# A first stage split by heads and interleaved with the start of the second, with unread matmuls in TensorE's waits

**Trace summary.** The page is one execution under the profiler, slowest core; times in us unless marked ns, Lnnn a source line. Parts: engine busy times, 40 slices in busy tenths (PEclk is TensorE's granted clock), DMA queues, the critical chain, the costliest instruction groups (busy, mean ns, idle before and its releaser), DMA issues.

```text
span 395.7 us, 9033 instructions
## 1 busy us (share of the span) xinstructions
PE 369.5 (93%) x2404; PEld 302.6 (76%) x2404; DVE 336.7 (85%) x1226; ACT 273.5 (69%) x1040; POOL 264.3 (67%) x293
## 2 busy tenths in 40 slices
PE   4999985578999999999999999999999999999995
PEld 2688851366788888888888888888888888878874
DVE  2677756876599999999999999999999999998640
ACT  2455545234488888888888887788788888877663
POOL 3977607883567777777777777777777777786000
PEclk9999995555599999999999999999999999999999
DMA  6600000000000000000000000000000000000000
GB/s 173 241 2 0 3 0 0 2 0 1 0 9 7 8 10 7 9 8 9 10 12 9 7 9 7 8 10 7 9 8 9 8 8 8 7 11 12 9 8 13
DMA packets 7584, 6.74 MB, mean 17 GB/s; under 512 B 880, under 2 KB 6256, under 8 KB 7536
## 3 DMA queue, kind: packets, MB, share of 16 engines
q1 hardware_dynamic: 7536, 6.19, 5.2%
HBM read 4.09 MB, written 2.10 MB: 16 GB/s over the span
## 4 chain that ended last, share of the span: by engine, by line
DVE 50%; issue 14%; PE 13%; ACT 1%; POOL 1%; DVEq 1%
DVE kvs L939 13%; PE bank L372 12%; DVE att L948 7%; DVE mem L997 5%; DVE h L1017 4%; DVE rden L931 4%; DVE bank L1002 3%; DVE bank L1009 3%; DVE kvs L917 3%; DVE bank L899 2%; PE bank L514 1%; DVE bank L923 1%; DVE bank L971 1%; POOL qc L329 1%; DVE res L988 1%
## 5 line engine op out<-in xcount | busy, mean ns | idle before, releaser
L329 POOL TENSOR_TENSOR qc<-kvs,qn 128x512 f32<-128x512 f32 x64 | 81.4, 1272 | 19.5 <-DVE kvs L939 15.2
L372 PEld LDWEIGHTS bank<-h,gwh 128*128 128x128 f32 x512 | 72.7, 201 | 20.8 <-DVE h L1017 17.9
L317 POOL TENSOR_TENSOR kv<-kv,qkv 128x512 f32<-128x512 f32 x64 | 81.0, 1268 | 3.3 <-DVE kvs L939 0.8
L939 DVE TENSOR_TENSOR_SCAN kvs<-bank,kv 128x256 f32<-128x256 f32 x128 | 81.4, 659 | 0.5 <-POOL qc L329 0.5
L372 PE MATMUL bank<-h,gwh 128*128 128x32 f32 x512 | 76.5, 274 | 4.7 <-DVE h L1017 4.6
L709 ACT ACTIVATE hid<-bank,gw 128x128 f32<-128x128 f32 x256 | 76.3, 372 | 1.6 <-PE bank L372 1.5
L372 PE MATMUL bank<-w,h 128*128 128x512 f32 x128 | 73.0, 653 | 0.0
L372 PE MATMUL bank<-w,hsq 128*128 128x128 f32 x512 | 71.2, 282 | 1.8 <-ACT hsq L717 1.8
L735 ACT ACTIVATE gt<-bank 128x64 f32<-128x64 f32 x128 | 30.2, 236 | 50.9 <-PE bank L372 49.9
L372 PEld LDWEIGHTS bank<-w,hsq 128*128 128x128 f32 x512 | 62.2, 191 | 3.4 <-ACT hsq L717 2.9
L372 PE MATMUL bank<-h,whw 128*128 128x64 f32 x256 | 52.6, 289 | 0.0
(11 more groups left out here) (112 smaller groups left out, 704.6 us busy)
## 6 DMA issues: line engine op xcount, KB each, us to landing
XT<-in_x_t_dram SPq DMA_DIRECT2D x8, 256.0 KB, 5.6
out_dram<-res SPq DMA_DIRECT2D x32, 64.0 KB
w<-in_w_dram SPq DMA_DIRECT2D x2, 512.0 KB, 5.1
aw<-in_aw_dram SPq DMA_DIRECT2D x1, 192.0 KB, 5.5
gwx<-in_gw_dram SPq DMA_DIRECT2D x1, 128.0 KB, 4.6
gwh<-in_gw_dram SPq DMA_DIRECT2D x1, 128.0 KB, 4.2
cwk<-in_cwk_dram SPq DMA_DIRECT2D x1, 64.0 KB, 1.9
cwv<-in_cwv_dram SPq DMA_DIRECT2D x1, 64.0 KB, 2.0
```

What stands on the lines that cost most here:

```text
L317: pool.tensor_tensor(kv[:, a * D:b * D, :].rearrange("p (d e) h -> p d e h", d=D // 2), kv[:, D * D + a:D * D + b, :].unsqueeze(2).broadca ...
L329: pool.tensor_tensor(qc[:, a:b, :, :], kvs[:, a * D:b * D, :].rearrange("p (d e) h -> p d e h", d=D // 2), qn[:, p, a:b, :].unsqueeze(2).b ...
L372: return pe.matmul(dst, w, rhs, start=start, stop=True, skip_group_check=True)
L939: dve.tensor_tensor_scan(flat(kvs[:, a:b, :]), scan_mask, flat(kv[:, a:b, :]), 0.0, ALU.mult, ALU.add).then_inc(kv_sum, 1)
```

**Old kernel.**

| | us |
|---|---|
| median of 3 runs | 396.55 (395.02 to 399.93) |
| the profiled execution, its time | 397.36 |
| its span | 395.7 |
| its mean granted clock | 0.939 |
| TensorE busy | 369.5 (93%) |
| VectorE busy | 336.7 (85%) |
| ScalarE busy | 273.5 (69%) |
| GpSimd busy | 264.3 (67%) |

**Computes.**

```python
# x: (32, 128, 128), cond: (32, 128), all float32
q = (x @ Wq + bq)        # to (b, H*s, hd), H = 16, hd = 8: row n = head * 128 + position
scores = softmax(q . keys of cond, over the 16 keys)         # (b, 2048, 16)
context = scores . values of cond                            # (b, 2048, 8)
context = context.transpose(0, 2, 1).reshape(b, 128, 128)    # <- rows n laid along the columns
c = context @ Wo + bo
q, k, v = c @ aWq, c @ aWk, c @ aWv                          # second attention
q = softmax(q per head); k = elu(k) + 1
a = q . (cumsum over heads of k v^T) / (cumsum over heads of k)
x = x + a @ aWo + abo
for t in range(128):     # gated recurrence over the positions, h starts as cond
    z, o = sigmoid([x_t, h] @ w_W + w_b)
    h = o * h + (1 - o) * tanh(x_t @ wx + bx + z * (h @ wh + bh))
out = x + mixture of the best 2 of 8 experts of h (w1, relu squared, w2)
```

**Modification.**

- **Units** are four batches by eight heads (`QUADS` = 8 groups, two halves). Units 0 to 7 are heads 0 to 7 of all batches, units 8 to 15 heads 8 to 15. Key blocks are kept for all batches (`kbd` of 32), made four batches by eight heads at a time, and all queries (`qT`) stay too. `q_of` runs once a unit in the first half and not in the second.
- **Units 8 to 15** (but for the scores of 8) move into the `ramp()` of TensorE, ScalarE and VectorE, between the operations of tiles 0 to 3. `qkv_of` of tiles 0 and 1 waits for `c_sb` 8, of tile 2 for 16.
- **Transfers**: keys' and queries' weights and the first x go to ScalarE's queue; the joint matrix's inputs (`aw`, `cwoT`, 256 KB) go ahead of the rest of x on SyncE's.
- **Joint matrix**: formed before the first scores, its bias right after them. VectorE's scan mask shares the bias' bank and waits for its copy.
- **Unread matmuls**: `fill(n, bank)` writes 256 columns of products that nothing reads, 34 of them: 24 before the first `gates_x`, 7 in tile 0 and 3 in tile 1. The three priming ones go. TensorE's tiles 0 to 2 are written out, its pipeline loop starts at 3.
- **Small ones**: `whw` and the first `h2` move from VectorE to GpSimd; `head_max` drops a wait, `query_sum` gains one.

The diff, cut:

```diff
-        KV = [(condT[:, :], cond_t), (cols[:, :], cols_d), (cwk[:, :], cwk_d), (cwv[:, :], cwv_d)]
+        KV = [(condT[:, :], cond_t), (cols[:, :], cols_d), (cwv[:, :], cwv_d)]
+        KEYS = [(cwk[:, :], cwk_d)]
+        KV_ALL = 16 * (len(KV) + len(KEYS))
         Q = [(cwq[:, :], cwq_d)]
-        LATE = [(aw[:, :], aw_d), (cwoT[:, :], cwo_t), (awo[:, :], awo_d), (gwx[:, :], gw_d[0:C, :]), (gwh[:, :], gw_d[C:2 * C, :]),
+        JOINT = [(aw[:, :], aw_d), (cwoT[:, :], cwo_t)]
+        LATE = [(awo[:, :], awo_d), (gwx[:, :], gw_d[0:C, :]), (gwh[:, :], gw_d[C:2 * C, :]),
...
+        def key_blocks(engine, b, n, half):
+
+            a, z = half * HALF, (half + 1) * HALF
+            return engine.tensor_tensor(kbd[:, b:b + n, a:z, :],
+                                        m_head[:, a:z].unsqueeze(1).unsqueeze(3).broadcast_to([P, n, HALF, H]),
+                                        kr[:, :, b:b + n].rearrange("p g b -> p b g").unsqueeze(2)
+                                        .broadcast_to([P, n, HALF, H]), ALU.mult)
+
+        def scores_bank(u):
+
+            return Z if u % 2 else QKV if u < QUADS else MEM
+
+        def probs_bank(u):
+
+            return TR if u >= QUADS or u % 2 else MEM
+
+        def context_bank(u):
+
+            return OUT if u >= QUADS else ATT if u % 2 else HID
...
-            load_x(0)
-            for dst, src in Q:
-                sp.dma_start(dst, src).then_inc(w_q, 16)
+            for dst, src in JOINT:
+                sp.dma_start(dst, src).then_inc(w_joint, 16)
...
+            pool.wait_ge(kr_sb, 2)
+            key_blocks(pool, GROUP, GROUP, 0).then_inc(kbd_ok, 1)
             pool.wait_ge(vr_sb, 1)
             value_blocks(0)
-            pool.wait_ge(kr_sb, 2)
-            for u in range(2, PAIRS):
-                key_pair(u)
-                value_blocks(u - 1)
-            value_blocks(PAIRS - 1)
-
-            pool.wait_ge(w_kv, 16 * len(KV))
+            for g in range(2, QUADS):
+                key_blocks(pool, GROUP * g, GROUP, 0).then_inc(kbd_ok, 1)
+                value_blocks(g - 1)
+            value_blocks(QUADS - 1)
+            pool.wait_ge(w_kv, KV_ALL)
...
+            pool.tensor_copy(h2[:, 1, STEPS - 1, :, 1], condT[:, :]).then_inc(h_init, 1)
+            for g in range(QUADS):
+                key_blocks(pool, GROUP * g, GROUP, 1).then_inc(kbd_ok, 1)
+                if g == 0:
+                    pool.wait_ge(w_late, LATE_ALL)
+                    pool.tensor_scalar(whw[:, :], whw_raw[:, :], 0.5, None, ALU.mult).then_inc(h_init, 1)
...
             pe.wait_ge(w_q, 16 * len(Q))
-            q_of(0)
+            pe.wait_ge(x_in[0], 16)
+            mm(bank[7][:, 0:2 * P], cwq[:, :], XT[:, 0:2, :].rearrange("p b s -> p (b s)"))
             pe.wait_ge(consts, 1)
             pe.wait_ge(kvm, 1)
             mm(keys_early, rep_d[:, :], kmask[:, :, 0:EARLY]).then_inc(kr_ps, 1)
+            mm(bank[7][:, 2 * P:4 * P], cwq[:, :], XT[:, 2:4, :].rearrange("p b s -> p (b s)")).then_inc(q_ps, 1)
             pe.wait_ge(kvm, 2)
             mm(bank[3][:, 0:D * B], rep_h[:, :], vmask[:, :, :].rearrange("p d b -> p (d b)")).then_inc(vr_ps, 1)
+            pe.wait_ge(w_joint, 16 * len(JOINT))
+            mm(HID[:, 0:3 * P], cwoT[:, :], aw[:, :]).then_inc(awc_ps, 1)
...
+                half, g = u // QUADS, u % QUADS
+                pe.wait_ge(q_sb, g + 1)
                 if u == 0:
-                    pe.wait_ge(kbd0_ok, 2)
-                else:
-                    pe.wait_ge(kbd_ok, 2 * u)
+                    pe.wait_ge(kbd0_ok, 1)
+                pe.wait_ge(kbd_ok, u + 1)
                 at_least(pe, s_sub, u - 1)
-                for i in range(2):
-                    j = 2 * (u % 2) + i
-                    last = mm(bank[u % 2][:, i * H * H:(i + 1) * H * H], qT[:, u // 2 % 2, j * P:(j + 1) * P],
-                              kbd[:, j, :, :].rearrange("p h g -> p (h g)"))
+                if u == QUADS:
+                    pe.wait_ge(pT_sb, QUADS - 1)
+                for j in range(GROUP):
+                    last = mm(scores_bank(u)[:, j * P:(j + 1) * P], qT[:, g, j * P:(j + 1) * P],
+                              kbd[:, GROUP * g + j, half * HALF:(half + 1) * HALF, :].rearrange("p h g -> p (h g)"), start=j == 0)
                 last.then_inc(s_ps, 1)
...
             pe.wait_ge(ident_ok, 1)
-            for u in range(PAIRS):
-                if u + 1 < PAIRS:
-                    scores(u + 1)
-                if u % 2 == 0 and u // 2 + 1 < B // GROUP:
-                    q_of(u // 2 + 1)
+            q_of(1)
+            mm(DV[:, 0:3 * P], bco.broadcast_to([P, P]), aw[:, :]).then_inc(awc_ps, 1)
+            for u in range(QUADS):
+                scores(u + 1)
+                if u + 2 < QUADS:
+                    q_of(u + 2)
                 probs_T(u)
                 if u:
                     context(u - 1)
-                if u == PAIRS - 4:
-                    pe.wait_ge(w_late, LATE_ALL)
-                    mm(bank[6][:, 0:3 * P], cwoT[:, :], aw[:, :]).then_inc(awc_ps, 1)
-                if u == PAIRS - 2:
-                    pe.wait_ge(awc_sb, 1)
-                    mm(bank[6][:, 0:3 * P], bco.broadcast_to([P, P]), aw[:, :]).then_inc(awc_ps, 1)
-            pe.wait_ge(s_sub, PAIRS - 1)
-            mm(Z[:, :], w1[:, 0, :], w1[:, 0:4, :].rearrange("p e d -> p (e d)")).then_inc(prime_z, 1)
-            pe.wait_ge(pT_sb, PAIRS - 1)
-            mm(MEM[:, :], w1[:, 0, :], w1[:, 0:4, :].rearrange("p e d -> p (e d)")).then_inc(prime_m, 1)
-            pe.wait_ge(c_sb, PAIRS - 1)
-            mm(QKV[:, :], w1[:, 0, :], w1[:, 0:4, :].rearrange("p e d -> p (e d)")).then_inc(prime_q, 1)
-            context(PAIRS - 1)
+            context(QUADS - 1)
             pe.wait_ge(consts, 2)
-            pe.wait_ge(c_sb, PAIRS)
+            pe.wait_ge(w_late, LATE_ALL)
...
+            def fill(n, unread):
+
+                for _ in range(n):
+                    mm(unread[:, 0:2 * P], w1[:, 0, :], w1[:, 0:2, :].rearrange("p e d -> p (e d)"))
...
             def ramp():
+                scores(9)
                 qkv_of(0)
+                probs_T(8)
+                scores(10)
+                scores(11)
+                context(8)
+                probs_T(9)
                 qkv_of(1)
+                context(9)
+                probs_T(10)
+                fill(2, HID)
+                context(10)
+                probs_T(11)
+                fill(2, HID)
+                context(11)
+                scores(12)
+                scores(13)
+                fill(1, HID)
+                scores(14)
+                probs_T(12)
+                fill(2, HID)
+                context(12)
+                scores(15)
+                probs_T(13)
+                fill(2, HID)
+                context(13)
+                probs_T(14)
+                fill(2, HID)
+                context(14)
+                probs_T(15)
+                att_T(0)
+                fill(2, HID)
+                context(15)
+                fill(2, HID)
                 qkv_of(2)
+                fill(3, HID)
                 qkv_of(3)
-                att_T(0)
+                fill(2, HID)
                 project_out(0)
+                fill(4, HID)
                 gates_x(0, 0)
+                memory_x(0, 0)
+                step_gates(0, 0, 0)
+                step_memory(0, 0, 0)
+                fill(1, HID)
+                qkv_of(4)
+                fill(1, HID)
+                step_gates(0, 0, 1)
+                x_rows(0, 0)
...
+                att_T(1)
+                fill(1, HID)
+                step_gates(0, 0, 2)
+                step_memory(0, 0, 2)
+                project_out(1)
+                fill(3, HID)
+                step_gates(0, 0, 3)
+                step_memory(0, 0, 3)
+                fill(1, HID)
+                gates_x(1, 1)
...
+                att_T(2)
+                fill(2, OUT)
+                step_gates(1, 1, 2)
+                step_memory(1, 1, 2)
+                fill(1, OUT)
...
+            for dst, src in KEYS:
+                act.dma_start(dst, src).then_inc(w_kv, 16)
+            for dst, src in Q:
+                act.dma_start(dst, src).then_inc(w_q, 16)
+            act.dma_start(XT[:, 0:GROUP, :], x_t[:, 0:GROUP, :]).then_inc(x_in[0], 16)
...
+            act.wait_ge(awc_ps, 1)
+            act.activation(awc[:, :], HID[:, 0:3 * P], ACT.Copy).then_inc(awc_sb, 1)
+            group_q(1)
+            act.wait_ge(awc_ps, 2)
+            act.activation(qkvb[:, :], DV[:, 0:3 * P], ACT.Copy).then_inc(awc_sb, 1)
+            for u in range(QUADS):
+                exps(u)
+                if u + 2 < QUADS:
+                    group_q(u + 2)
+                probs_out(u)
...
                 qkv_bias(0)
-                gates_bias(0)
+                exps(8)
                 qkv_out(0, 0)
+                exp_qk(0, 0)
+                probs_out(8)
+                exps(9)
                 qkv_bias(1)
```

(88 more changed lines are left out.)

196 lines of the change are left out of this document (103 added, 93 removed).

**Forecast.** It took TensorE to bound stage one, a chain through all engines the ramp, VectorE the later tiles. First step 4.1 earlier plus 10.3 in eleven steps, 14.4 off 397.36, gave 383.0; median 0.8 lower, 382 us; range 375 to 393.

**Effect.** Faster: a run takes 2.8% less time than it did.

| | before | changed |
|---|---|---|
| median | 395.81 us (395.02 to 399.93, 4 runs) | 385.06 us (384.73 to 386.46, 4 runs) |
| ratio, 95% interval | | 0.9715 (0.9642 to 0.9788) |
| profiled execution, span | 397.36, 395.7 | 384.91, 383.2 |
| mean granted clock | 0.939 | 0.999 |
| first scores | 10.47 | 10.63 |

The medians lie 10.8 us apart (2.7%), the profiled executions 12.5. All executions of the changed kernel stand at 0.998 to 1.000 and within 1.7 us. The mean clock doesn't tell all: in another group of 11 executions of the kernel before, two with the same mean of 0.947 took 394.26 and 396.75 us.

The account below looks back on a forecast made before the run.

Parts of the forecast that it names:

- the likeliest case: Whole kernel: clock stays at full speed and the ramp runs as laid out; 382 us, own range 378 to 385, chance 0.52.
- Clock kept, eleven steps at VectorE's pace: Eleven recurrence steps after the first: at full clock they take 25.4 us instead of 35.73, 10.3 gained.
- Start: Up to the first scores (time T): reordered products and transfers bring them from 10.47 to about 9.6, gain 0.9 us.
- The bound given, 10.5: Start of the kernel: latest time laid for the first scores, if the input is late.
- First half: Units 0 to 7, from first scores at T: 3.05 us a unit with queries, last normalisation ending at T + 28.5 = 38.1.
- Ramp: First half's end to first recurrence step: VectorE's work 32.3 us plus waits 3.5, first step at 73.9 against 78.03.
- TensorE's free time: In the ramp: TensorE's work, unread matmuls included, sums to 29.5 of 35.8 us.
- rival C: Clock falls as the ramp starts and stays down, TensorE sets the ramp; 416 us or more, chance 0.10.
- Rival A: Ramp not shorter: cross waits of 7.6 instead of 3.5 us put the first step at 78; 386 us, chance 0.17.
- Rival D: Better: clock rises early (T = 8.8), no ramp waits, first step 69.6, steps at 2.08 us; 376 us, chance 0.07.
- Rival B: Clock falls once in the ramp and returns, some 13 us at half clock costing 6.5; 388.5 us, chance 0.14.
- At nothing: Items costed at zero, among them two small weight operations moved to GpSimd among its key blocks, 0.6 us, hidden.

**Why the prediction was right, point by point.**

The forecast was 382 us, range 375 to 393, and the likeliest case (clock kept, ramp as laid) is the one that came, at the edge of its own range of 378 to 385. The measured median is 3 us above the forecast. Its gain of 14.4 us compares with 12.5 between the profiled executions; between the medians it is 10.8, and the execution profiled before had a mean clock of 0.939, the lowest seen.

- **Clock kept, eleven steps at VectorE's pace**: 10.3 forecast, 10.05 measured (35.73 to 25.68). Right, mechanism and size. That the unread matmuls do it, and not the overlap, was argued then and is shown by the kernel without them.
- **Start, 0.9 of the 4.1**: this is the term that failed. First scores were laid at 9.6 and came at 10.63, 0.16 later than before. The key product did move ahead, but only by a little (the keys' copy at 8.33 for 8.38, forecast at 7.1): the first product waited for value weights that landed 1.57 us later than before, behind x and the query weights of the second queue, and the joint product filled what was left. The bound given, 10.5, was just passed, and for a cause near the one named there (transfers delaying the inputs); but the kernel with one queue took the delay away and started no earlier, so the joint product and the query weights bind the start as well. That the joint weights delayed the inputs, which the forecast named for a start after 10.5, is not shown. A gain of 0.3 from issue time was counted; the one-queue kernel, which does without it, starts its scores at 10.60, so nothing of it shows.
- **First half**: T + 28.5 forecast for its last normalisation, T + 29.4 measured (40.04 less 10.63). The unit is 3.09 us and not 3.05. The rest is the second unit: its scores started at T + 4.02, because its key blocks wait for the second key copy, and the third scores at T + 6.8, for T + 5.95 forecast. The run with eight early keys takes part of that out.
- **Ramp**: 35.8 forecast, 35.34 measured, by two errors that cancel, which is luck. VectorE's busy time is 30.12 us, not 32.3 (the durations there add up to 32.7, but neighbours overlap in the trace, so a sum of durations overstates), and its idle time is 5.2, not 3.5; 2.8 of it are three waits for contexts that stand behind other work on TensorE, of which I had found two.
- **TensorE's free time**: the 29.5 of 35.8 us were wrong. The rows after show 33.68 of 35.34, and the kernel with twice as many that some 3 us are free, where 6.3 were counted. The spacing of starts was the wrong measure here, since it leaves out TensorE's waits for weights and hand-overs; it did not enter the time, only rival C's price, which by the rows would be higher.
- **Rival A** (ramp not shorter) did not come: VectorE was idle 1.7 us more than forecast, and the rival needed 4.1. Its sign, waits of VectorE over 4 us, was nearly there: those put down to TensorE and ScalarE come to 3.9. **Rival D** (clock up early, no waits, short steps) did not come either; its first scores and its idle time are both refuted by the rows above. **Rival B and C** (the clock falls) did not come with 34 unread matmuls. That the clock can fall there is real, since it came at once when ten were gone (+6.3 us, for B's 6.5) and when all were (+10.2). What B says of the way back was a misreading: it put 13 us at half clock, but the earlier trace rows show only the last 12 us of a low stretch that began near 61, and without the ten some 17 us ran low. C, a low clock through the whole ramp with the unread matmuls in it, no run shows.
- **At nothing**: GpSimd's key blocks ended at 39.6 and tile 0's keys started at 43.19, so they were hidden as said.

What stays open: what sets the rise and the fall exactly, the first rise (before 10.47 in one execution, at about 14 or later in two others) among them. The same 1.30 us of work in 2 held the clock in one execution and lost it in another.

**What to carry to other kernels.**

Look at the granted clock by slice before anything else: here the restructuring alone brought some 2 us, not told apart from nothing, and 3 to 4 once the clock held, and holding the clock alone, with work that nobody reads, brought 6 or more. At the start go by the durations of matmuls, not by that row. Put such work in every wait of TensorE between two dense stages, not only in the first, and stop when the stretch's busy time nears its length: the next ones cost most of their price (10.1 us of 14.6 here). A wait that is taken off a chain is worth what the engine that sets the pace was idle for it, no more.

**What the runs showed of the hardware.**

- A transfer issued on a second queue can delay those of the first: value weights of 64 KB, issued at 1.73, took 4.0 us to land beside 320 KB on ScalarE's queue, and 2.0 when everything was on one and x came behind them. The Trainium skill's page DMA: Bandwidth & Descriptors (Issuing engines are not separate DMA queues) says that the queues interleave on the same engines and that only issue time is saved; the trace agrees in so far as the first product came no sooner (5.77, for 4.22 with one queue), and adds that a small transfer that is wanted first can lose by it; that the engines are the same no row here shows.
- A low clock stayed low beside dense work, and a high one stayed high beside thinner work. In the kernel before it stayed at 0.50 through 11.84 us of work in 12.19; in the kernel without unread matmuls it stayed at 1.00 through 20.62 in 25.50.
- The thin end of the ramp, a chain over four engines, took 10.82 us at half clock and 8.77 at full, with VectorE's work the same. The ramp of the kernel before took 19.8 us at half clock, and the same at full clock with 25 unread matmuls in it.
- The clock's first rise is not in the granted clock's row. TensorE's passes took twice their time until shortly before 10.47 in the profiled execution of the kernel before, and until 14 or later in both kernels made from it with unread matmuls, and the row had 1.00 throughout. It was worth about 2 us.
